# The first projection reordered: statistics by batch, roots between block writes, weights on another queue, four split buffers

**Trace summary.** The page is one execution under the profiler, slowest core; times in us unless marked ns, Lnnn a source line. Parts: engine busy times, 40 slices in busy tenths (PEclk is TensorE's granted clock), DMA queues, the critical chain, the costliest instruction groups (busy, mean ns, idle before and its releaser), DMA issues.

```text
span 1876.6 us, 30808 instructions
## 1 busy us (share of the span) xinstructions
PE 1713.5 (91%) x10574; PEld 725.7 (39%) x10574; DVE 1373.9 (73%) x2373; ACT 1143.1 (61%) x2396; POOL 308.2 (16%) x407
## 2 busy tenths in 40 slices
PE   3599999999998989999789999999999999999876
PEld 2234444444443355665312322222222222222355
DVE  5578888788888246464798888888888888883386
ACT  2236767665665644333315777777777777777776
POOL 4100000002221226454500000000000000000265
PEclk9669999999998899999657999999999999998998
DMA  7645545342320112221421111111101111000000
GB/s 208 163 67 137 133 137 137 66 48 42 45 45 12 31 27 63 61 79 46 114 52 18 18 18 18 18 18 18 18 18 18 18 18 18 1 2 1 1 23 23
DMA packets 97578, 93.73 MB, mean 50 GB/s; under 512 B 47215, under 2 KB 75508, under 8 KB 95377
## 3 DMA queue, kind: packets, MB, share of 16 engines
q1 hardware_dynamic: 79872, 48.01, 15.7%
q0 software_dynamic: 9920, 37.87, 5.7%
q10 hardware_dynamic: 7632, 5.88, 1.2%
HBM read 48.03 MB, written 40.86 MB: 47 GB/s over the span
## 4 chain that ended last, share of the span: by engine, by line
PE 71%; DVE 13%; ACT 5%; issue 4%; DMA 3%; POOL 3%; ACTq 1%; POOLq 0%; DVEq 0%; SPq 0%
PE ps L863 20%; PE ps L847 18%; PE ps L814 17%; DVE rowmax L1497 7%; PE ps L1044 2%; PE ps L1024 2%; DMA k_parts<-Q 2%; PE ps L1016 2%; PE ps L1034 2%; PE ps L879 2%; ACTq L1154 1%; PE ps L817 1%; PE ps L850 1%; ACT probs L1237 1%; PE ps L1001 1%
## 5 line engine op out<-in xcount | busy, mean ns | idle before, releaser
L1497 DVE TENSOR_REDUCE rowmax<-ps 128x1 f32<-128x1024 f32 (+7 forms) x1024 | 977.0, 987 | 215.4 <-PE ps L814 121.0
L1237 ACT ACTIVATE probs<-ps 128x512 f32<-128x512 f32 (+3 forms) x1280 | 604.0, 537 | 267.4 <-PE ps L850 129.2
L814 PE MATMUL ps<-K,Q 72*128 72x512 bf16 (+3 forms) x1792 | 537.4, 378 | 36.9 <-DVE rowmax L1497 28.0
L847 PE MATMUL ps<-Q,K 75*128 75x512 bf16 (+3 forms) x1792 | 559.7, 364 | 11.1 <-ACT probs L1237 6.4
L847 PEld LDWEIGHTS ps<-Q,K 75*128 75x128 bf16 x1792 | 168.6, 98 | 373.6 <-ACT probs L1237 130.3
L863 PE MATMUL ps<-probs,V 128*9 128x512 f32 (+3 forms) x2560 | 288.8, 541 | 0.1
L814 PEld LDWEIGHTS ps<-K,Q 72*128 72x128 bf16 x1792 | 160.1, 100 | 277.4 <-DVE rowmax L1497 98.4
L1237 ACT ACTIVATE wu<-ps 128x512 f32<-128x512 f32 x256 | 142.0, 608 | 44.7 <-PE ps L847 43.9
L1237 ACT ACTIVATE wg<-ps 128x512 f32<-128x512 f32 x256 | 143.7, 601 | 29.0 <-PE ps L847 27.1
L593 POOL TENSOR_SCALAR rtmp<-mv 128x4 f32<-128x4 f32 x8 | 1.9, 233 | 805.5 <-DVE mv L1416 805.5
L817 PE MATMUL ps<-causal,identb 128*128 128x128 bf16 x512 | 117.1, 230 | 0.0
(11 more groups left out here) (233 smaller groups left out, 1642.7 us busy)
## 6 DMA issues: line engine op xcount, KB each, us to landing
dispatch<-wg POOLq DMA_DIRECT2D x16, 1170.0 KB, 8.1
Q<-q_parts SPq DMA_DIRECT2D x288, 64.0 KB
K<-k_parts SPq DMA_DIRECT2D x144, 64.0 KB
q_parts<-Q POOLq DMA_DIRECT2D x16, 384.0 KB, 3.6
Q<-dispatch SPq DMA_DIRECT2D x78, 65.0 KB, 1.9
probs<-returned SPq DMA_DIRECT2D x8, 512.0 KB, 4.2
k_parts<-Q POOLq DMA_DIRECT2D x8, 384.0 KB, 7.7
V<-v SPq DMA_DIRECT2D x16, 144.0 KB
```

Of the source, the lines that this page charges most:

```text
L814: last = pe.matmul(buf[:, c:e], Q[0:CROSS, slot, j, i * P:(i + 1) * P], K[0:CROSS, slot, kj, c:e], start=True, stop=not diag)
L847: last = pe.matmul(ps[:, bank, c:HALF], K[0:KROWS, q, kj, t * P:(t + 1) * P], Q[0:KROWS, q, j, h * HALF + c:(h + 1) * HALF], start=True, s ...
L1237: act.activation(prob(l, 4 * m + j)[:, c:HALF], ps[:, B_BANKS[(4 * m + j) % 3], c:HALF], ACT.Exp, scale=SCALE).then_inc(sl["exp_done"], 1)
L1497: dve.tensor_reduce(rowmax[:, par, 8 * j + i:8 * j + i + 1], score_a(i % 2)[:, 0:hd.keys(i)], AX, ALU.max).then_inc(sl["max_done"], 1)
```

**Starting point.**

| what | value |
|---|---|
| time, median of 3 runs | 1867.89 us (1867.44 to 1876.86) |
| profiled execution: time, span | 1878.42 us, 1876.6 us |
| TensorE matmul busy | 1713.5 us (91%) |
| VectorE busy | 1373.9 us (73%) |
| ScalarE busy | 1143.1 us (61%) |
| GpSimd busy | 308.2 us (16%) |
| TensorE busy from 70 to 80 us | 0.53 us |
| granted TensorE clock, 80 to 120 us | 0.50 |
| moved by DMA in the first 130 us | 19.49 MB |

**Computes.**

```python
x = h                                              # (4, 1024, 128) float32
x = x + attn0(layernorm(x), Wqvk, Wo)              # 16 heads of 8, causal
x = x + experts(layernorm(x), router, gate, up, down)   # 8 experts of 352, top 2
x = x + attn1(layernorm(x), w_q, w_k, w_v, w_o, g) # RMS norm, 16 heads, 4 KV heads, position factor
x = x + ffn1(layernorm(x), W1, b1, ..., W2, b2)    # 128 -> 512 -> 128

def layernorm(x):
    return (x - mean(x)) / sqrt(var(x) + 1e-5)
# the first projection, which the change touches:
q, v, k = split(layernorm(h) @ Wqvk)               # (4, 1024, 16, 8) each
```

**Change tried.** Six things are done. VectorE takes the statistics of batch 0 before the first two normalisations, batch 1 after them, and batches 2 and 3 after blocks 0 and 2. GpSimd takes the inverse roots of batch 0 before its last constants, and those of batches 1, 2 and 3 ahead of the writes of blocks 0, 1 and 3. GpSimd's fill of the rows of ones moves to its start. The weights are started by SyncE behind the input, on the input's queue, and no longer by ScalarE. The first layer's parts get two more buffers, in the room of `attn`, with a semaphore for each of the four; the first write into `attn` waits for all block writes. TensorE and ScalarE no longer wait for the last constants before the projection.

```diff
+        parts_ahead = attn[:, :, :].rearrange("p t d -> p (t d)")[:, 0:2 * SPL * GW].bitcast(BF16)\
+            .rearrange("p (two a c n) -> p two a c n", two=2, a=2, c=SPL)
+        def parts_of(l, u):
+            if l == 0 and u % 4 >= 2:
+                return parts_ahead[:, u % 2, :, :, :]
+            return parts[:, u % 2, :, :, :]
...
-            s[l]["parts_written"] = [sem(f"parts_written{l}_{half}") for half in range(2)]
+            s[l]["parts_written"] = [sem(f"parts_written{l}_{k}") for k in range((4, 2)[l])]
...
         @block.sync
+            for dst, source in weights:
+                sp.dma_start(dst, source).then_inc(w_in, 16)
...
         @block.gpsimd
+            def inverse_of_batch(b):
+                pool.wait_ge(s[0]["stats_ready"], b + 1)
+                apart(pool)
+                tiles = slice(b * BT, (b + 1) * BT)
+                own.done(pool.tensor_scalar(rtmp_b[:, tiles], mv_all[:, tiles, 1], LN_EPS, 1.0, ALU.add, ALU.mult))
+                own.done(pool.tensor_tensor(rstd_all[:, tiles], rtmp_b[:, tiles], power_b[:, :], ALU.pow))
+                pool.sem_inc(rstd_first if b == 0 else s[0]["rstd_ready"], 1)
+            own.done(pool.memset(ones_rows(0, 2), TWO_ONES))
+            pool.sem_inc(k_ones, 1)
...
             pool.wait_ge(consts, 4)
+            inverse_of_batch(0)
...
             def write_parts(l):
+                        if l == 0 and u in (0, 1, 3):
+                            inverse_of_batch((1, 2, None, 3)[u])
+                        written = sl["parts_written"][u % len(sl["parts_written"])]
                         pool.wait_ge(sl["split_done"], 2 * u + 2 + AT_ONE)
...
-            own.done(pool.memset(ones_rows(0, 2), TWO_ONES))
-            pool.sem_inc(k_ones, 1)
-            inverse_of_batches()
             write_parts(0)
...
         @block.scalar
-            for dst, src in weights:
-                act.dma_start(dst, src).then_inc(w_in, 16)
...
-                    if not isinstance(v, int) or v > 0:
-                        act.wait_ge(sl["parts_written"][half], 32 * v)
+                    ring = len(sl["parts_written"])
+                    if u >= ring:
+                        act.wait_ge(sl["parts_written"][u % ring], 32 * (u // ring))
...
         @block.vector
                 if l == 0:
-                    for b in range(B):
-                        statistics_of_batch(b)
+                    statistics_of_batch(0)
                 norm(0)
                 norm(1)
                 if l == 0:
-                    dve.wait_ge(sl["rstd_ready"], B - 1 + AT_ONE)
+                    statistics_of_batch(1)
                 for v in range(NG // 2 - 1):
                     for half in range(2):
...
                         body(2 * v + half, half, True)
+                        if l == 0 and half == 0 and v + 2 < B:
+                            statistics_of_batch(v + 2)
...
+                    if l == 0 and g == 0 and h == 0:
+                        for written in sl["parts_written"]:
+                            dve.wait_ge(written, 32 * NG // len(sl["parts_written"]))
```

More of the change, by code:

```diff
@@ L524, in _ @@
                 sp.wait_ge(sl["v_taken"], NG + AT_ONE)
-                for half in range(2):
-                    sp.wait_ge(sl["parts_written"][half], 32 * (NG // 2))
+                for written in sl["parts_written"]:
+                    sp.wait_ge(written, 32 * NG // len(sl["parts_written"]))
                 load(0, 2)
@@ L636, in scatter_tile @@
                                         bounds_check=2 * B * S - 1, oob_is_err=False).then_inc(tile_out[k], 16)
-            def inverse_of_batches():
-                for b in range(B):
[L640 to L645, removed]
             def inverse_rms(u):
@@ L670, in write_parts @@
                             inverse_rms(len(TAKE) + u)
+                        if l == 0 and u in (0, 1, 3):
+                            inverse_of_batch((1, 2, None, 3)[u])
+                        written = sl["parts_written"][u % len(sl["parts_written"])]
                         pool.wait_ge(sl["split_done"], 2 * u + 2 + AT_ONE)
                         pool.dma_start(q_parts[l][:, :, bass.ts(u, GW)].rearrange("c p n -> p c n"),
-                                       parts[:, half, 0, :, :]).then_inc(sl["parts_written"][half], 16)
+                                       parts_of(l, u)[:, 0, :, :]).then_inc(written, 16)
                         pool.dma_start(k_parts[l][:, :, bass.ts(u, GW)].rearrange("c p n -> p c n"),
-                                       parts[0:rows_k, half, 1, :, :]).then_inc(sl["parts_written"][half], 16)
-            own.done(pool.memset(ones_rows(0, 2), TWO_ONES))
-            pool.sem_inc(k_ones, 1)
-            inverse_of_batches()
+                                       parts_of(l, u)[0:rows_k, 1, :, :]).then_inc(written, 16)
             write_parts(0)
@@ L1131, in feed_forward @@
                     ff_out(u, 0)
-            pe.wait_ge(consts, 5)
+            pe.wait_ge(consts, 4)
             pe.wait_ge(wqvk_in, 16)
             project(0)
+            pe.wait_ge(consts, 5)
             pe.wait_ge(w_in, 16 * len(weights))
@@ L1185, in body @@
                             src = qk32[0:r, n, :]
-                        act.activation(parts[0:r, half, n, 0, :], src, ACT.Copy).then_inc(sl["hi_done"], 1)
+                        act.activation(parts_of(l, u)[0:r, n, 0, :], src, ACT.Copy).then_inc(sl["hi_done"], 1)
                     act.wait_ge(sl["v_out"], u + 1)
@@ L1194, in body @@
                         act.wait_ge(sl["rest_done"], 2 * u + n + 1 + AT_ONE)
-                        act.activation(parts[0:r, half, n, 1, :], rest[0:r, n, :], ACT.Copy)\
+                        act.activation(parts_of(l, u)[0:r, n, 1, :], rest[0:r, n, :], ACT.Copy)\
                             .then_inc(sl["mid_done"], 1)
@@ L1320, in ff_prepare @@
                     act.activation(hT_all[:, bass.ts(u, GW)], ps[:, third, :], ACT.Copy).then_inc(ff["h_ready"], 1)
-            act.wait_ge(consts, 5)
             project(0)
@@ L1443, in norm @@
                         dve.wait_ge(sl["rstd_ready"], u + 1 + AT_ONE)
-                    elif isinstance(u, int) and u < 2:
+                    elif u < 2:
                         dve.wait_ge(rstd_first, 1)
+                    else:
+                        dve.wait_ge(sl["rstd_ready"], u // 2 + AT_ONE)
                     if not isinstance(u, int) or u > 0:
@@ L1468, in body @@
                         dve.wait_ge(sl["hi_done"], 2 * u + n + 1)
-                        dve.tensor_tensor(rest[0:rows[n], n, :], src[n], parts[0:rows[n], half, n, 0, :], ALU.subtract)\
+                        dve.tensor_tensor(rest[0:rows[n], n, :], src[n], parts_of(l, u)[0:rows[n], n, 0, :], ALU.subtract)\
                             .then_inc(sl["rest_done"], 1)
@@ L1472, in body @@
                         dve.wait_ge(sl["mid_done"], 2 * u + n + 1)
-                        dve.tensor_tensor(parts[0:rows[n], half, n, 2, :], rest[0:rows[n], n, :],
-                                          parts[0:rows[n], half, n, 1, :], ALU.subtract).then_inc(sl["split_done"], 1)
+                        dve.tensor_tensor(parts_of(l, u)[0:rows[n], n, 2, :], rest[0:rows[n], n, :],
+                                          parts_of(l, u)[0:rows[n], n, 1, :], ALU.subtract).then_inc(sl["split_done"], 1)
                 if l == 0:
-                    for b in range(B):
-                        statistics_of_batch(b)
+                    statistics_of_batch(0)
                 norm(0)
```

**Predicted.** The prediction took TensorE to bound the kernel over its whole span, but to wait in the first projection, where the change acts. It summed 14 - 7 + 17 = 24 us saved, forecasting 1844 us, between 1835 and 1856 us.

**Outcome.**

| | before | after |
|---|---|---|
| time, median | 1868.06 us (4 runs, 1867.44 to 1876.86) | 1851.95 us (4 runs, 1844.39 to 1856.86) |
| profiled execution: time, span | 1878.42 us, 1876.6 us | 1856.86 us, 1855.0 us |
| first copy of ScalarE starts | 28.15 us | 12.84 us |
| ScalarE idle for block writes | 20.9 us | 3.6 us |
| VectorE's last operation of the projection ends | 82.59 us | 55.70 us |

What follows compares the result with a forecast made beforehand.

Steps and rivals of the forecast that it cites:

- The earlier start: First projection, block 0: ScalarE's first copy comes near 14 us instead of 28.15 us, 14 us earlier.
- Statistics between the blocks: First projection: three batches' statistics, about 2.3 us each, now lie between blocks on a busy VectorE, costing about 7 us.
- Four buffers: First projection: blocks 4 to 7 wait only for writes of blocks 0 to 3, saving 17 of ScalarE's 20.9 us idle.
- all behind the projection moves forward whole: After the first projection: what follows depends on Q, K and TensorE alone and shifts earlier by the full 24 us.
- the competition between writes and loads: First projection: block writes share DMA engines with Q and K loads, so 17 of 20.9 us waits were taken as saved.
- The fear of one queue: Input's queue: at 100 GB/s, 8 MB takes 80 us, first row maxima near 95 us, time about 1880 us; slower 0.04.

**Why the prediction held, and which of its terms were off.**

The measured time, 1851.95 us, lies in the predicted range of 1835 to 1856 us and 8 us above the likeliest value of 1844. The sum was 14 us for an earlier start, less 7 for statistics between the blocks, plus 17 for shorter waits with four buffers: 24 us.

**Main cause of the measured outcome.** The kernel became faster by about 19 us (ratio 0.9899, 0.9872 to 0.9926) because the first projection ends earlier, and two parts of the change did it. The weight transfers left ScalarE, which before issued them until 26 us and so made its first copy at 28.15 us; now it makes it at 12.84 us. And four split buffers took away nearly all of ScalarE's waits for block writes, 20.9 us before and 3.6 us after. With the weights alone put back on ScalarE the first row maxima started 12.3 us later (74.35 against 62.04 us) and the kernel took 1862.05 us; with two buffers alone put back they started 12.7 us later and it took 1860.08 us. Either costs more than half of the 20.5 us gained at that point; the two overlap, as together they come to more than the whole.

**The earlier start: right in size, wrongly put down.** The prediction took 14 us, the trace has 15.3. (Its terms add up to a first copy at 14.7 us, which is 13.4 earlier; it rounded to 14 and 14.) It listed the statistics of four batches first and ScalarE's issues after them; but with the statistics in their new order and the weights on ScalarE the first copy still came at 27.53 us. ScalarE was the later of two things that held block 0. With all statistics taken first and the weights on the input's queue, the copy came at 18.87 us. The Trainium skill, "DMA: Bandwidth & Descriptors", section "Issuing engines are not separate DMA queues", says that issuing from several engines saves only the sequencer's time for issuing, usually little beside the transfer. Here that was the point and it was not little: three transfers held ScalarE's issue for 15.11 us.

**Statistics between the blocks: charged too much, and no gain is left of them.** The prediction charged 7 us. The earlier copy (15.3) and the shorter waits (20.9 - 3.6 = 17.3) come to 32.6 us; the projection ends 26.9 us earlier (55.70 against 82.59), so 5.7 us were given back between the blocks, where VectorE was busy 9.48 us in each 10 from 20 to 40 us. Not all of that is the statistics. With all of them taken first again, the first copy came at 18.87 us and the projection ended at 56.32: 37.5 us from one to the other, against 42.9. Of these 5.4 us, 2.3 are shorter waits for block writes (1.3 against 3.6), which leaves about 3 us for the statistics. That kernel had its first row maxima 1.5 us later and took 1851.12 us, no difference that can be measured.

**Four buffers: right.** 17 us of waits saved were expected, 17.3 measured. With two buffers put back alone ScalarE waited 26.0 us for block writes, so beside the earlier start the buffers take away more, 22.4 us.

**The step that failed: that all behind the projection moves forward whole.** The prediction let what follows move forward by all that the projection gains. By the measured terms the row maxima would have started near 55.7 us. The first quad's loads had not landed: V, the last of them, landed at 61.5 us, TensorE waited 12.5 us for it, VectorE 6.3. The prediction counted the competition between writes and loads only where writes hold ScalarE, not where loads hold TensorE. With the writes of blocks 4 to 7 held back until these loads had landed, V took 15.82 us instead of 21.06, and the row maxima started at 57.41 us, 0.7 us after the end of the projection. So 26.9 - 6.3 = 20.6 us remain, which is what the traces show at the first row maxima (20.5) and at the second pass (20.4). That the predicted 24 us came near is in part luck: its terms were 2.9 us too small together, and the wait that it left out took off 6.3. The rest of the distance, from 20.6 us to the 16 us between the medians, lies within the spread of the runs, 12 us in the kernel after.

**The fear of one queue: not seen.** The prediction's way to a slower kernel was weights and loads one behind the other in the input's queue at 100 GB/s. From 10 to 20 us the DMA engines moved 349 GB/s in the kernel after, and its loads began at 33.86 us, when block 1 was written, not when the weights allowed it.

**Open.** Whether an earlier landing of the first quad would shorten the kernel was not shown: in the run with held writes the 4.6 us gained were spent 39 us later, where 24 KB of negated maxima took 9.32 us behind the third quad's loads in the same queue. Its 1847.28 us is not told from 1851.95 by the intervals. The smaller parts of the change, the earlier roots and fill on GpSimd and the dropped waits for the last constants, were not undone, so what they add is not known; the first normalisation does wait for GpSimd's root, 2.31 us in the kernel after.

**What to carry to other kernels.**

An engine that issues transfers is held by them: most issues took ScalarE about 0.45 us here, but three behind 2.8 MB of other weights took 15.11 us, and its first copy waited for all of them. So start big transfers on an engine with no work of its own at that time. When a stage is shortened, look for the transfer that feeds the next one: its landing, not the end of the stage, may be the new limit, and moving other transfers out of its way can push them into the next wait. Parts that were changed together should be undone one by one; here the one that the title names first was worth nothing measurable, and the weights and the buffers about 12 us each at the first row maxima, 10 and 8 us of the time.

**What the runs showed of the hardware.**

A transfer of 24 KB behind larger ones in its queue took 9.32 us, where TensorE waited for it; with nothing ahead of it, nothing waited for it. The first two quads' loads reached only 90 GB/s at a DMA share of 0.56 with no block writes beside them, against 349 GB/s from 10 to 20 us of the kernel after, where input and weights moved. The Trainium skill, "DMA: Bandwidth & Descriptors", section "Why a DMA increments its semaphore by 16 and not by 1", says that a transfer is spread over the largest number of engines, up to 16, that divides the outermost dimension (above size 1) of both sides. The loads of Q and K have 8 rows outermost; by this rule that is 8 of 16 engines, by estimate a share of 0.50. The measured 0.56 is near that, but no run here changed the number of rows.
